# A linear-attention and feed-forward kernel on one core: the loop over eight tiles written out as 64 tiles

## Chip, core and metric

One core of one Trainium2 chip runs the whole program. The metric is device microseconds (us) from the first to the last instruction of a run and what lies around it; lower is better. The engines are TensorE (PE; its weight loads are listed as PEld), VectorE (DVE), ScalarE (ACT), GpSimd (POOL) and SyncE (SP, which issues the DMAs here).

## What is computed

```python
def reference(x, w_qkv, w_out, fc1_A, fc1_B, fc2_A, fc2_B, fc1_logits, fc2_logits):
    x = layernorm(x + attention(x, w_qkv, w_out))        # x: 8 x 1024 x 256, float32
    return layernorm(x + ffn(x, ...))

def attention(x, w_qkv, w_out):                          # 16 heads of 16
    q, k, v = split(x @ w_qkv)
    q, k = elu(rope(q) * SCALE) + 1, elu(rope(k) * SCALE) + 1
    # over positions t of a sequence, for every head:
    #   kv += outer(k[t], v[t]);  ks += k[t]
    #   out[t] = (q[t] @ kv) / max(q[t] . ks, 1e-6)
    return out @ w_out

def ffn(x, ...):
    # W1, W2: softmax-weighted sums of the 32 best of 64 low-rank products A[k] @ B[k]
    return gelu(x @ W1) @ W2
```

## The kernel before

The 8 x 1024 rows of x are 64 tiles of 128 rows, eight to a sequence. Attention runs first, tile by tile, and leaves its output in SBUF; then the feed-forward weights are composed out of 32 pairs of factors, and the feed-forward part runs over 16 groups of four tiles.

Each engine has its own hand-written program, and the engines meet by semaphores that only count up: "wait until the count is at least n" stands ahead of an instruction. There is no scheduler; the order on each engine is the order of the code. Attention is software-pipelined: `step(t)` of an engine works at once on several tiles, for instance on TensorE the projection of q and k for tile t+3 (`project_qk`, `split_product` at L847), the running sums of the keys (`add_keys`, L902), for tile t the projection of v, two transposes, the state (`add_to_state`, L889) and the scores (`scores`, L924), for tile t-1 the output from state and scores (`from_state` L936, `from_scores` L946), and for tile t-2 the output projection. TensorE's step begins with `add_keys` and ends with `scores`. VectorE masks the scores of tile t-1 in its step t (`mask_scores`, L676), one instruction per tile. ScalarE moves v out of PSUM into `v_parts` (L413); SyncE then copies halves of it from one half of the partitions to the other (`swap_v`, L276) and loads xT and x six tiles ahead (`next_tile`, L241 and L242). GpSimd does differences and sums in SBUF.

Steps -3 to 7 and 56 to 65 are written out by the generator with t as a plain number. The steps between stand in a hardware loop over i from 1 to 6, whose body holds eight steps; there t is a register expression, and so are the numbers waited for (n + 1 and the like) and the addresses with `bass.ds(t, 1)`:

```python
for t in range(first, UNROLL):
    step(t, t % UNROLL, None)
with engine.Fori(1, TILES // UNROLL - 1) as i:
    for u in range(UNROLL):
        step(UNROLL * i + u, u, i)
for t in range(TILES - UNROLL, last + 1):
    step(t, t % UNROLL, None)
```

All five engines run such a loop of their own. A sequence begins at each step with t % 8 == 0: there the state is cleared and not carried on, and step 1 of a sequence takes one half less from the state.

Of the kernel before, what the change touches and what calls it, by code (L numbers as in the profile page):

```python
# [16 lines left out]
TILES = BATCH * SEQ // P  # L17
TILES_PER_SEQ = SEQ // P
# [11 lines left out]
XRING = 8  # L30
UNROLL = TILES_PER_SEQ
KRING = 4
# [17 lines left out]
def build_program(nc, xT, x, w_qkv, w_out, consts, tri, rope_table, logits, factors, out):  # L50
    with ExitStack() as ctx:
# [148 lines left out]

        def tile_loop(engine, step, first=-3, last=TILES + 1):

            for t in range(first, UNROLL):
                step(t, t % UNROLL, None)
            with engine.Fori(1, TILES // UNROLL - 1) as i:
                for u in range(UNROLL):
                    step(UNROLL * i + u, u, i)
            for t in range(TILES - UNROLL, last + 1):
                step(t, t % UNROLL, None)

        def has(t, shift):

            return 0 <= t + shift < TILES if isinstance(t, int) else True

        def loads_of(t, u, i, shift):

            return (t + shift) // 2 + 1 if i is None else UNROLL // 2 * i + (u + shift) // 2 + 1

        def at(t, least):

            return t >= least if isinstance(t, int) else True

# [14 lines left out]
        def _(sp):  # L237
            tokens = x.rearrange("(t p) d -> t p d", p=P)

            def load_tile(t, p):  # L240
                sp.dma_start(xT_in[:, p, :], xT[bass.ds(t, 1)].rearrange("a p c -> (a p) c")).then_inc(s_xin[p], 16)  # L241
                sp.dma_start(flat(stream[:, bass.ds(t, 1), :]), tokens[bass.ds(t, 1)].rearrange("a p c -> (a p) c"))\  # L242
                    .then_inc(s_res[p], 16)
# [33 lines left out]

            def step(t, u, i):
                if has(t, 0):
                    swap_v(t, u % 2)  # L280
                if has(t, 6):
                    next_tile(t + 6, u % 2)

# [7 lines left out]

            tile_loop(sp, step, first=-2, last=TILES - 1)
            with sp.Fori(1, ROUNDS) as r:
# [33 lines left out]
        def _(pool):  # L327
# [36 lines left out]
            def add_y(n, p, loads):  # L364
                pool.wait_ge(s_res[p], 16 * loads)
                pool.wait_ge(y_used, n + 1)
                row = flat(stream[:, bass.ds(n, 1), :])
                nc.gpsimd.tensor_tensor(row, y_sb[:], row, ALU.add).then_inc(y_added, 1)  # L368

            def step(t, u, i):  # L370
                if has(t, -2):
                    split_o(t - 2)
                if has(t, 4):
                    split_x(t + 4, (u + 4) % XRING)
                if has(t, 0):
                    sum_q(t, u % 2)
                if has(t, 2):
                    split_k(t + 2, (u + 2) % KRING)
                if has(t, 3):
                    rope_sum(t + 3)  # L380
                if has(t, -2):
                    add_y(t - 2, u % 2, loads_of(t, u, i, -2))

# [3 lines left out]
            split_x(0, 0)  # L387
            tile_loop(pool, step)

# [10 lines left out]
        def _(act):  # L400
# [76 lines left out]

            def step(t, u, i):
                if has(t, 2):
                    features(t + 2)  # L480
                if has(t, 4):
                    split_x(t + 4, (u + 4) % XRING, loads_of(t, u, i, 4))
                if has(t, -1):
                    spread_v(t - 1, (u - 1) % 2)
                if has(t, 0):
                    move_q(t)
                    move_v(t, u % 2)
                    move_k(t)
                if has(t, 2):
                    split_k(t + 2, (u + 2) % KRING)  # L490
                if has(t, -2):
                    move_y(t - 2)
                if has(t, -1):
                    move_o(t - 1)
# [15 lines left out]
            act.wait_ge(zeroed, 3)  # L510
            tile_loop(act, step)

# [60 lines left out]
        def _(dve):  # L573
# [24 lines left out]

            def rope_part(n, u, sine):

                position = u % TILES_PER_SEQ
                table = rope_tab[:, position:position + 1, sine * HD:(sine + 1) * HD].broadcast_to([P, 2 * HEADS, HD])\
                    .rearrange("p h (a c) -> p h a c", a=2)
                qk = b_qk.rearrange("p (h a c) -> p h a c", a=2, c=HD // 2)
                to = (rope_sin if sine else rope_cos).rearrange("p (h a c) -> p h a c", a=2, c=HD // 2)
                return nc.vector.tensor_tensor(to, qk[:, :, ::-1, :] if sine else qk, table, ALU.mult)  # L606

            def rope_cosine(n, u):

                dve.wait_ge(qk_ready, n + 1)  # L610
                if at(n, 1):

                    dve.wait_ge(roped_ready, n)
                rope_part(n, u, 0)

            def rope_sine(n, u):

                rope_part(n, u, 1).then_inc(qk_used, 1)

# [16 lines left out]

            def carry(t, u):
                if at(t, 1):

                    dve.wait_ge(state_ready, 2 * t)  # L640
                if u % TILES_PER_SEQ == 0:
                    nc.vector.memset(b_state, 0.0).then_inc(carry_ready, 1)
                else:
                    mask_state(u % 2, 0).then_inc(carry_ready, 1)

# [22 lines left out]
            def layer_norm1(n):  # L668

                dve.wait_ge(y_added, n + 1)  # L670
                nc.vector.bn_stats(flat(stats1[:, bass.ds(n, 1), :]), flat(stream[:, bass.ds(n, 1), :])).then_inc(stats1_ready, 1)

# [7 lines left out]

            def normalise_q(n, u):

                q = q_norm[:, u % 2, :]
                heads = q.rearrange("p (h c) -> p h c", c=HD)
# [14 lines left out]

            def step(t, u, i):  # L700
                if has(t, 0):
                    carry(t, u)
                if has(t, -1):
                    mask_scores(t - 1)
                if has(t, 1):
                    normalise_q(t + 1, (u + 1) % UNROLL)
                    if (u + 2) % TILES_PER_SEQ == 0:
                        nc.vector.memset(b_ksum, 0.0).then_inc(ksum_zeroed, 1)
                if has(t, 2):
                    finish_features(t + 2, (u + 2) % KRING)  # L710
                if has(t, 3):
                    rope_cosine(t + 3, (u + 3) % UNROLL)
                if has(t, 0):
                    dve.wait_ge(state_ready, 2 * t + 1)
                    mask_state(u % 2, 1).then_inc(mid_ready, 1)
                if has(t, 3):
                    rope_sine(t + 3, (u + 3) % UNROLL)
                if has(t, -3):
                    layer_norm1(t - 3)

            nc.vector.memset(b_acc, 0.0).then_inc(acc_zeroed, 1)
            step(-3, -3 % UNROLL, None)

# [7 lines left out]
            for fc in range(2):  # L731
# [4 lines left out]
                .then_inc(factor_w_ready, 1)  # L736
            tile_loop(dve, step, first=-2)

# [101 lines left out]
        def _(pe):  # L840
# [108 lines left out]

            def step(t, u, i):  # L950
                parity = u % 2
                if has(t, 0):

                    pe.wait_ge(carry_ready, t + 1)
                    pe.wait_ge(ksum_used, t + 1)
                    if (u + 1) % TILES_PER_SEQ:
                        add_keys(1, parity)
                if has(t, 1):
                    running_sum(t + 1, 1 - parity)
                if has(t, 3):  # L960
                    project_qk(t + 3, (u + 3) % XRING)
                if has(t, 0):
                    if at(t, 1):

                        pe.wait_ge(scores_masked, t)
                    pe.wait_ge(qnorm_ready, t + 1)
                    transpose(b_qT, q_norm[:, parity, :]).then_inc(qT_psum, 1)
                    project_v(t, u % XRING)
                    transpose_k(t, u % KRING)
                if has(t, -2):  # L970
                    output_projection(t - 2)
                if has(t, -1):
# [3 lines left out]
                    if at(t, 2):  # L976

                        pe.wait_ge(o_used, t - 1)
                    from_state(1 - parity, u % TILES_PER_SEQ == 1)
                if has(t, 0):  # L980

                    pe.wait_ge(v_used, t + 1)
                    if has(t, 1):
                        pe.wait_ge(ksum_used, t + 2)
                    if (u + 2) % TILES_PER_SEQ == 0:

                        pe.wait_ge(ksum_zeroed, t // TILES_PER_SEQ + 1 if i is None else i + 1)
                    add_to_state(0, parity, u % KRING)
                if has(t, -1):
# [4 lines left out]
                if has(t, 0):  # L994

                    pe.wait_ge(mid_ready, t + 1)
                    add_to_state(1, parity, u % KRING)

# [6 lines left out]
            pe.wait_ge(w_low, KT)  # L1005
            step(-3, -3 % UNROLL, None)

# [11 lines left out]
            pe.wait_ge(acc_zeroed, 1)  # L1019
            tile_loop(pe, step, first=-2)  # L1020

# [140 lines left out]
```

## Time and profile before

| | us |
|---|---|
| median of 3 runs | 979.43 |
| runs | 975.53, 979.43, 979.5 |
| profiled execution, its time | 972.85 |
| span in that execution | 971.0 |
| TensorE busy (matmul) | 890.1 (92%) |
| VectorE busy | 672.1 (69%) |
| ScalarE busy | 558.2 (57%) |
| GpSimd busy | 344.9 (36%) |

The times of stretches and instructions below come from the one profiled execution, counted in us from the span's start. A line such as "L902" is a line of the kernel before. An engine's idle time is given with what ended it ("releaser"); "issue" means that the profile shows nothing that it waited for. Matmul times are modelled by the profile, so starts are surer than ends.

### The profile page before, as it was taken

What the parts mean: (1) busy time and instruction counts of PE and PEld (TensorE: products, weight loads), DVE (VectorE), ACT (ScalarE), POOL (GpSimd) and SP (SyncE); (2) the same over time, 40 slices, a digit from 0 to 9 for tenths busy, and PEclk for the clock granted to TensorE, in tenths of its full rate; (3) what the DMA queues carried; (4) which work ended last, traced back from release to release, by engine and by line L of the source; (5) the groups of instructions that cost most, each with busy time, mean ns of one, the idle gap of its engine ahead of it and who ended that gap; (6) DMA issues with size and microseconds to landing.
All of it is one profiled execution on the core that took longest, in us unless ns stands there. A gap on an engine that the chain in (4) does not pass through costs nothing.

```text
span 971.0 us, 36095 instructions
## 1 busy us (share of the span) xinstructions
PE 890.1 (92%) x14264; PEld 764.9 (79%) x14264; DVE 672.1 (69%) x1505; ACT 558.2 (57%) x1294; POOL 344.9 (36%) x408
## 2 busy tenths in 40 slices
PE   3899979989798897999879999999999999999996
PEld 2788868878687786888767898888888888888885
DVE  5788868868688685888656666666666666666664
ACT  3687767857677676778745556333333333444441
POOL 3677757757577575777550000000000000000000
PEclk9999989989999898999989999999999999999998
DMA  6422212212122121221139891111111111111101
GB/s 175 108 56 66 66 41 67 57 47 68 43 62 68 38 68 39 66 66 45 25 96 229 222 228 35 44 43 43 43 51 57 43 43 43 43 43 43 43 23 44
DMA packets 45668, 66.33 MB, mean 68 GB/s; under 512 B 5732, under 2 KB 39140, under 8 KB 45540
## 3 DMA queue, kind: packets, MB, share of 16 engines
q1 hardware_dynamic: 45540, 64.36, 23.4%
q8 instruction: 112, 1.84, 0.8%
q14 instruction: 16, 0.13, 0.0%
HBM read 39.18 MB, written 8.39 MB: 49 GB/s over the span
## 4 chain that ended last, share of the span: by engine, by line
issue 63%; POOL 16%; ACT 14%; PE 3%; DMA 1%; DVE 1%; POOLq 1%; ACTq 0%; SPq 0%; DVEq 0%
POOL scratch L334 7%; POOL qT L354 4%; ACT v_pairs L425 4%; ACT scratch L440 4%; POOL w_hl L345 3%; ACT qT_heads L471 2%; ACT w_hl L406 2%; PE psum L847 2%; ACT qT_heads L470 1%; PE psum L924 1%; POOL stream L368 1%; DMA slot<-w_qkv 0%; DMA xT_in<-xT 0%; POOL split_store L362 0%; PE psum L946 0%
## 5 line engine op out<-in xcount | busy, mean ns | idle before, releaser
L847 PE MATMUL psum<-wqkv_hl,w_hl 128*128 128x512 f32 (+1 forms) x1536 | 354.9, 380 | 16.6 <-DVE wqkv_hl L594 9.3
L847 PEld LDWEIGHTS psum<-wqkv_hl,w_hl 128*128 128x128 f32 x1536 | 268.0, 194 | 67.2 <-issue 20.2
L561 ACT ACTIVATE split_store<-psum 128x512 fp32r<-128x512 f32 x128 | 76.8, 600 | 203.2 <-PE psum L847 203.1
L1100 PE MATMUL psum<-w_hl,split_store 128*128 128x512 f32 x512 | 179.6, 396 | 0.0
L396 POOL TENSOR_TENSOR rstd<-var,exponent 128x4 f32<-128x4 f32 x16 | 16.1, 1007 | 440.4 <-DVE var L665 440.4
L1102 PE MATMUL psum<-w_hl,split_store 128*128 128x256 f32 x512 | 142.2, 278 | 0.0
L815 DVE TENSOR_TENSOR split_store<-scratch,split_store 128x512 fp32r<-128x512 f32 x128 | 88.6, 692 | 60.9 <-ACT scratch L565 60.7
L1100 PEld LDWEIGHTS psum<-w_hl,split_store 128*128 128x128 f32 x512 | 96.2, 188 | 21.6
L1037 PE MATMUL psum<-split_store 128*128 128x256 f32 (+1 forms) x576 | 94.6, 327 | 4.7 <-DVE split_store L751 4.7
L1102 PEld LDWEIGHTS psum<-w_hl,split_store 128*128 128x128 f32 x512 | 96.3, 188 | 0.0
L1037 PEld LDWEIGHTS psum<-split_store 128*128 128x128 f32 x576 | 83.2, 194 | 15.9 <-DVE split_store L751 4.9
L676 DVE TENSOR_TENSOR scores_sb<-psum,const_sb 128x1024 f32<-128x1024 f32 x64 | 78.4, 1225 | 20.2 <-PE psum L924 20.2
L606 DVE TENSOR_TENSOR scratch<-psum,rope_tab 128x512 f32<-128x512 f32 x128 | 86.9, 681 | 5.1 <-PE psum L847 4.8
L440 ACT ACTIVATE scratch<-scratch 128x512 f32<-128x512 f32 x64 | 40.5, 633 | 82.0 <-POOL scratch L334 82.0
L334 POOL TENSOR_TENSOR scratch<-scratch 128x512 f32<-128x512 f32 x64 | 82.2, 1285 | 10.2 <-DVE scratch L606 10.0
L902 PE MATMUL psum<-w_hl 128*128 128x256 f32 x240 | 48.9, 322 | 31.1 <-issue 28.0
L565 ACT ACTIVATE scratch<-psum 128x512 f32<-128x512 f32 x128 | 76.2, 595 | 0.0
L354 POOL TENSOR_TENSOR qT<-qT_heads 128x256 f32<-128x256 f32 x64 | 46.6, 729 | 82.4 <-ACT qT_heads L471 82.4
L824 DVE TENSOR_TENSOR stream<-psum,stream 128x256 f32 (+1 forms) x64 | 27.2, 425 | 59.7 <-PE psum L1102 58.5
L339 POOL TENSOR_TENSOR w_hl<-xT_in,w_hl 128x256 fp32r<-128x256 f32 x64 | 52.8, 825 | 35.6 <-ACT w_hl L406 35.6
L633 DVE TENSOR_TENSOR state_sb<-psum,const_sb 128x64 f32<-128x64 f32 x120 | 26.1, 217 | 56.3 <-PE psum L889 56.0
L902 PEld LDWEIGHTS psum<-w_hl 128*128 128x128 f32 x240 | 35.1, 201 | 36.8 <-issue 29.2
(97 smaller groups left out, 1547.0 us busy)
## 6 DMA issues: line engine op xcount, KB each, us to landing
slot<-factors SPq DMA_DIRECT2D x64, 320.0 KB, 4.4
xT_in<-xT SPq DMA_DIRECT2D x64, 128.0 KB, 3.0
stream<-x SPq DMA_DIRECT2D x64, 128.0 KB, 2.8
v_parts<-v_parts SPq DMA_DIRECT2D x128, 64.0 KB, 2.0
scratch<-stream SPq DMA_DIRECT2D x16, 512.0 KB, 2.9
out<-stream SPq DMA_DIRECT2D x16, 512.0 KB, 2.9
slot<-w_qkv SPq DMA_DIRECT2D x2, 384.0 KB, 3.9
slot<-w_out SPq DMA_DIRECT2D x1, 256.0 KB, 4.3
```

The source lines that it names most:

```text
L334: nc.gpsimd.tensor_tensor(roped, rope_cos, rope_sin, ALU.add).then_inc(roped_ready, 1)
L354: nc.gpsimd.tensor_tensor(qT[:, p], qT_heads[:, :, 0, :], qT_heads[:, :, 1, :], ALU.add).then_inc(qT_summed, 1)
L440: copy(feat_relu, roped, ACT.Relu).then_inc(relu_done, 1)
L561: copy(hT_hl[:, 0, f, :], bank[f % RING], ACT.Gelu_apprx_tanh)
L606: return nc.vector.tensor_tensor(to, qk[:, :, ::-1, :] if sine else qk, table, ALU.mult)
L676: nc.vector.tensor_tensor(scores_sb[:], b_scores[:, :, 0:4 * HALF].rearrange("p r (h q) -> p r h q", h=4), const("score_mask").unsqueeze(1 ...
L815: nc.vector.tensor_tensor(hT_hl[:, 1, f, :], gelu_out[:, f % 2], hT_hl[:, 0, f, :].bitcast(F32), ALU.subtract).then_inc(h_low, 1)
L847: product = mm(to, left[a], right[b], start=start and first and i == 0, stop=(last and i == 2) or not start, skip_group_check=not start)
L902: last = mm(b_ksum, tri_r[:, which], k_hl[:, p, i], start=False, stop=True, skip_group_check=True)
L1037: last = mm(to, part[a][:, left], part[b][:, right], start=start and i == 0, stop=True, skip_group_check=True)
L1100: mm(to.rearrange("p (a n) -> p a n", a=2), high, w2_hl[:, :, f, :], start=(f == 0), stop=True, skip_group_check=True)
L1102: last = mm(to[:, DIM:2 * DIM], low, w2_hl[:, 0, f, :], start=False, stop=True, skip_group_check=True)
```

## The change

The loop over i is gone. `tile_steps` calls `step(t)` for every t from -3 (or -2) to 65 at generation time, so that all 64 tiles stand in each engine's program as straight code; t is a number everywhere, the waits are against constants, and the addresses in `stream`, `stats1`, x and xT are constants too. `has`, `at` and `loads_of` are reduced to their cases for numbers, and the arguments u and i go away. The instructions of a step, their order, their buffers and the DMAs are the same. The loops of the feed-forward part stay.

```diff
-        def tile_loop(engine, step, first=-3, last=TILES + 1):
-
-            for t in range(first, UNROLL):
-                step(t, t % UNROLL, None)
-            with engine.Fori(1, TILES // UNROLL - 1) as i:
-                for u in range(UNROLL):
-                    step(UNROLL * i + u, u, i)
-            for t in range(TILES - UNROLL, last + 1):
-                step(t, t % UNROLL, None)
+        def tile_steps(step, first=-3, last=TILES + 1):
+
+            for t in range(first, last + 1):
+                step(t)
 
         def has(t, shift):
-
-            return 0 <= t + shift < TILES if isinstance(t, int) else True
+            return 0 <= t + shift < TILES
...
-                sp.dma_start(xT_in[:, p, :], xT[bass.ds(t, 1)].rearrange("a p c -> (a p) c")).then_inc(s_xin[p], 16)
+                sp.dma_start(xT_in[:, p, :], xT[t]).then_inc(s_xin[p], 16)
...
-                row = flat(stream[:, bass.ds(n, 1), :])
+                row = stream[:, n, :]
...
-            def step(t, u, i):
-                parity = u % 2
+            def step(t):
+                parity = t % 2
                 if has(t, 0):
 
                     pe.wait_ge(carry_ready, t + 1)
                     pe.wait_ge(ksum_used, t + 1)
-                    if (u + 1) % TILES_PER_SEQ:
+                    if (t + 1) % TILES_PER_SEQ:
                         add_keys(1, parity)
...
-            tile_loop(pe, step, first=-2)
+            tile_steps(step, first=-2)
```

## Rows read from the trace of the kernel before

**Rows 1.** The page: busy time, instruction queues, chain of waits

```profile
PE 890.1 (92%) x14264; PEld 764.9 (79%) x14264; DVE 672.1 (69%) x1505; ACT 558.2 (57%) x1294; POOL 344.9 (36%) x408
...
q8 instruction: 112, 1.84, 0.8%
q14 instruction: 16, 0.13, 0.0%
...
issue 63%; POOL 16%; ACT 14%; PE 3%; DMA 1%; DVE 1%; POOLq 1%; ACTq 0%; SPq 0%; DVEq 0%
```

**Rows 2.** Stretches: length, busy (instructions) of PE PEld DVE ACT POOL, clock, DMA, GB/s

```profile
33.20:79.70 46.50, 43.63 (x1279) 38.32 (x1279) 38.79 (x76) 37.18 (x97) 32.19 (x40) 1.00 0.24 64
79.70:133.60 53.90, 51.20 (x1470) 44.67 (x1470) 44.83 (x90) 42.95 (x112) 39.69 (x49) 1.00 0.23 63
133.60:194.10 60.50, 52.97 (x1470) 46.05 (x1470) 44.61 (x90) 42.98 (x112) 39.51 (x49) 0.94 0.21 56
...
487.30:971.00 483.70, 468.36 (x2572) 398.44 (x2572) 309.05 (x769) 211.36 (x397) 29.24 (x21) 0.99 0.25 73
...
138.60:142.40 3.80, 3.79 (x12) 3.11 (x13) 2.21 (x6) 0.00 (x0) 0.00 (x0) 0.50 0.02 4
```

**Rows 3.** VectorE's timeline: start, duration, instruction, idle before; masks of the scores

```profile
33.21 1.23 DVE L676 TENSOR_TENSOR scores_sb<-psum,const_sb 128x1024 f32<-128x1024 f32 x1 [0.54 <-PE psum L924]
...
79.71 1.23 DVE L676 TENSOR_TENSOR scores_sb<-psum,const_sb 128x1024 f32<-128x1024 f32 x1 [0.21 <-PE psum L924]
...
93.13 1.22 DVE L676 TENSOR_TENSOR scores_sb<-psum,const_sb 128x1024 f32<-128x1024 f32 x1 [0.21 <-PE psum L924]
...
133.55 1.23 DVE L676 TENSOR_TENSOR scores_sb<-psum,const_sb 128x1024 f32<-128x1024 f32 x1 [0.25 <-PE psum L924]
...
153.36 1.23 DVE L676 TENSOR_TENSOR scores_sb<-psum,const_sb 128x1024 f32<-128x1024 f32 x1 [0.21 <-PE psum L924]
...
375.65 1.23 DVE L676 TENSOR_TENSOR scores_sb<-psum,const_sb 128x1024 f32<-128x1024 f32 x1 [0.21 <-PE psum L924]
...
395.42 1.23 DVE L676 TENSOR_TENSOR scores_sb<-psum,const_sb 128x1024 f32<-128x1024 f32 x1 [0.21 <-PE psum L924]
...
435.99 1.23 DVE L676 TENSOR_TENSOR scores_sb<-psum,const_sb 128x1024 f32<-128x1024 f32 x1 [0.21 <-PE psum L924]
```

**Rows 4.** TensorE's timeline in the loop, idle before in brackets

```profile
86.63 0.38 PE L924 MATMUL psum<-qT_heads,kT 32*64 32x64 f32 x17 [0.38 <-issue]
...
120.83 1.57 PE L847 MATMUL psum<-wqkv_hl,w_hl 128*128 128x512 f32 x6
...
132.56 0.95 PE L924 MATMUL psum<-qT_heads,kT 32*64 32x64 f32 x64
138.61 1.19 PE L902 MATMUL psum<-w_hl 128*128 128x256 f32 x4 [5.10 <-issue]
139.60 2.76 PE L847 MATMUL psum<-wqkv_hl,w_hl 128*128 128x512 f32 x6
...
356.03 1.65 PE L847 MATMUL psum<-wqkv_hl,w_hl 128*128 128x512 f32 x6 [0.97 <-issue]
...
380.41 1.20 PE L902 MATMUL psum<-w_hl 128*128 128x256 f32 x4 [4.80 <-issue]
```

**Rows 5.** TensorE's waits, 79.7 to 436: us in total, times, longest us

```profile
PE psum L902 <- issue: 28.0, 11, 5.1
...
PE psum L847 <- issue: 6.0, 11, 1.0
...
PE psum L924 <- issue: 0.8, 3, 0.4
```

**Rows 6.** Waits in the straight steps, 33.2 to 79.7

```profile
PE psum L889 <- ACT v_parts L413: 2.8, 7, 1.2
...
PEld psum L924 <- issue: 0.2, 1, 0.2
```

**Rows 7.** SyncE's DMA queue, its waits, 79.7 to 436

```profile
SPq L276 <- ACT v_parts L413: 225.0, 48, 10.6
```

More of the change, by code:

```diff
@@ L30 @@
 XRING = 8
-UNROLL = TILES_PER_SEQ
 KRING = 4
@@ L199, in build_program, with loads_of, at @@
         block = ctx.enter_context(nc.Block())
-        def tile_loop(engine, step, first=-3, last=TILES + 1):
-            for t in range(first, UNROLL):
-                step(t, t % UNROLL, None)
-            with engine.Fori(1, TILES // UNROLL - 1) as i:
-                for u in range(UNROLL):
-                    step(UNROLL * i + u, u, i)
-            for t in range(TILES - UNROLL, last + 1):
-                step(t, t % UNROLL, None)
-        def has(t, shift):
-            return 0 <= t + shift < TILES if isinstance(t, int) else True
[L215 to L221, printed above, removed]
+        def tile_steps(step, first=-3, last=TILES + 1):
+            for t in range(first, last + 1):
+                step(t)
+        def has(t, shift):
+            return 0 <= t + shift < TILES
+        def loads_of(n):
+            return n // 2 + 1
+        def at(n, least):
+            return n >= least
         def group_loop(engine, step):
@@ L240, in load_tile @@
             def load_tile(t, p):
-                sp.dma_start(xT_in[:, p, :], xT[bass.ds(t, 1)].rearrange("a p c -> (a p) c")).then_inc(s_xin[p], 16)
-                sp.dma_start(flat(stream[:, bass.ds(t, 1), :]), tokens[bass.ds(t, 1)].rearrange("a p c -> (a p) c"))\
+                sp.dma_start(xT_in[:, p, :], xT[t]).then_inc(s_xin[p], 16)
+                sp.dma_start(stream[:, t, :], tokens[t])\
                     .then_inc(s_res[p], 16)
@@ L276, in swap_v @@
                     sp.dma_start(v_parts[to, p, 1, :], v_parts[rows, p, 2 * half, :]).then_inc(v_swapped, 16)
-            def step(t, u, i):
+            def step(t):
                 if has(t, 0):
-                    swap_v(t, u % 2)
+                    swap_v(t, t % 2)
                 if has(t, 6):
-                    next_tile(t + 6, u % 2)
+                    next_tile(t + 6, t % 2)
             next_tile(2, 0)
@@ L290, in _ @@
                 gather(0, s, s, True)
-            tile_loop(sp, step, first=-2, last=TILES - 1)
+            tile_steps(step, first=-2, last=TILES - 1)
             with sp.Fori(1, ROUNDS) as r:
@@ L366, in add_y, with step @@
                 pool.wait_ge(y_used, n + 1)
-                row = flat(stream[:, bass.ds(n, 1), :])
+                row = stream[:, n, :]
                 nc.gpsimd.tensor_tensor(row, y_sb[:], row, ALU.add).then_inc(y_added, 1)
-            def step(t, u, i):
+            def step(t):
                 if has(t, -2):
@@ L373, in step @@
                 if has(t, 4):
-                    split_x(t + 4, (u + 4) % XRING)
+                    split_x(t + 4, (t + 4) % XRING)
                 if has(t, 0):
-                    sum_q(t, u % 2)
+                    sum_q(t, t % 2)
                 if has(t, 2):
-                    split_k(t + 2, (u + 2) % KRING)
+                    split_k(t + 2, (t + 2) % KRING)
                 if has(t, 3):
@@ L381, in step @@
                 if has(t, -2):
-                    add_y(t - 2, u % 2, loads_of(t, u, i, -2))
+                    add_y(t - 2, t % 2, loads_of(t - 2))
             nc.gpsimd.memset(v_pairs[:], 0.0).then_inc(zeroed, 1)
@@ L387, in _ @@
             split_x(0, 0)
-            tile_loop(pool, step)
+            tile_steps(step)
             pool.wait_ge(var1_ready, 1)
@@ L476, in move_k, with step @@
                 copy(kT[:], b_kT.rearrange("p (k n) -> p k n", k=KT), ACT.Copy).then_inc(kT_ready, 1)
-            def step(t, u, i):
+            def step(t):
                 if has(t, 2):
@@ L481, in step @@
                 if has(t, 4):
-                    split_x(t + 4, (u + 4) % XRING, loads_of(t, u, i, 4))
+                    split_x(t + 4, (t + 4) % XRING, loads_of(t + 4))
                 if has(t, -1):
-                    spread_v(t - 1, (u - 1) % 2)
+                    spread_v(t - 1, (t - 1) % 2)
                 if has(t, 0):
                     move_q(t)
-                    move_v(t, u % 2)
+                    move_v(t, t % 2)
                     move_k(t)
                 if has(t, 2):
-                    split_k(t + 2, (u + 2) % KRING)
+                    split_k(t + 2, (t + 2) % KRING)
                 if has(t, -2):
@@ L510, in _ @@
             act.wait_ge(zeroed, 3)
-            tile_loop(act, step)
+            tile_steps(step)
             def move_x1T(g, first_bank):
@@ L597, in _, with rope_part @@
             dve.wait_ge(s_const, 16)
-            def rope_part(n, u, sine):
-                position = u % TILES_PER_SEQ
+            def rope_part(n, sine):
+                position = n % TILES_PER_SEQ
                 table = rope_tab[:, position:position + 1, sine * HD:(sine + 1) * HD].broadcast_to([P, 2 * HEADS, HD])\
@@ L606, in rope_part, with rope_cosine @@
                 return nc.vector.tensor_tensor(to, qk[:, :, ::-1, :] if sine else qk, table, ALU.mult)
-            def rope_cosine(n, u):
+            def rope_cosine(n):
                 dve.wait_ge(qk_ready, n + 1)
@@ L613, in rope_cosine, with rope_sine @@
                     dve.wait_ge(roped_ready, n)
-                rope_part(n, u, 0)
-            def rope_sine(n, u):
-                rope_part(n, u, 1).then_inc(qk_used, 1)
+                rope_part(n, 0)
+            def rope_sine(n):
+                rope_part(n, 1).then_inc(qk_used, 1)
             def finish_features(n, slot):
@@ L635, in mask_state, with carry @@
                     const("head_mask").unsqueeze(1).broadcast_to([P, KT, PAIR]), ALU.mult)
-            def carry(t, u):
+            def carry(t):
                 if at(t, 1):
                     dve.wait_ge(state_ready, 2 * t)
-                if u % TILES_PER_SEQ == 0:
+                if t % TILES_PER_SEQ == 0:
                     nc.vector.memset(b_state, 0.0).then_inc(carry_ready, 1)
                 else:
-                    mask_state(u % 2, 0).then_inc(carry_ready, 1)
+                    mask_state(t % 2, 0).then_inc(carry_ready, 1)
             def fence(semaphore, value):
@@ L670, in layer_norm1 @@
                 dve.wait_ge(y_added, n + 1)
-                nc.vector.bn_stats(flat(stats1[:, bass.ds(n, 1), :]), flat(stream[:, bass.ds(n, 1), :])).then_inc(stats1_ready, 1)
+                nc.vector.bn_stats(stats1[:, n, :], stream[:, n, :]).then_inc(stats1_ready, 1)
             def mask_scores(n):
@@ L679, in mask_scores, with normalise_q @@
                     ALU.mult).then_inc(scores_masked, 1)
-            def normalise_q(n, u):
-                q = q_norm[:, u % 2, :]
+            def normalise_q(n):
+                q = q_norm[:, n % 2, :]
                 heads = q.rearrange("p (h c) -> p h c", c=HD)
@@ L698, in normalise_q, with step @@
                                                op0=ALU.min, op1=ALU.mult).then_inc(qnorm_ready, 1)
-            def step(t, u, i):
+            def step(t):
                 if has(t, 0):
-                    carry(t, u)
+                    carry(t)
                 if has(t, -1):
@@ L705, in step @@
                 if has(t, 1):
-                    normalise_q(t + 1, (u + 1) % UNROLL)
-                    if (u + 2) % TILES_PER_SEQ == 0:
+                    normalise_q(t + 1)
+                    if (t + 2) % TILES_PER_SEQ == 0:
                         nc.vector.memset(b_ksum, 0.0).then_inc(ksum_zeroed, 1)
                 if has(t, 2):
-                    finish_features(t + 2, (u + 2) % KRING)
+                    finish_features(t + 2, (t + 2) % KRING)
                 if has(t, 3):
-                    rope_cosine(t + 3, (u + 3) % UNROLL)
+                    rope_cosine(t + 3)
                 if has(t, 0):
                     dve.wait_ge(state_ready, 2 * t + 1)
-                    mask_state(u % 2, 1).then_inc(mid_ready, 1)
+                    mask_state(t % 2, 1).then_inc(mid_ready, 1)
                 if has(t, 3):
-                    rope_sine(t + 3, (u + 3) % UNROLL)
+                    rope_sine(t + 3)
                 if has(t, -3):
@@ L721, in _ @@
             nc.vector.memset(b_acc, 0.0).then_inc(acc_zeroed, 1)
-            step(-3, -3 % UNROLL, None)
+            step(-3)
             dve.wait_ge(w_high, KT + 1)
@@ L736, in _ @@
                 .then_inc(factor_w_ready, 1)
-            tile_loop(dve, step, first=-2)
+            tile_steps(step, first=-2)
             def split_factors(fc, n, s):
@@ L948, in from_scores, with step @@
                 last.then_inc(o_ready, 1)
-            def step(t, u, i):
-                parity = u % 2
+            def step(t):
+                parity = t % 2
                 if has(t, 0):
@@ L960, in step @@
                 if has(t, 3):
-                    project_qk(t + 3, (u + 3) % XRING)
+                    project_qk(t + 3, (t + 3) % XRING)
                 if has(t, 0):
@@ L967, in step @@
                     transpose(b_qT, q_norm[:, parity, :]).then_inc(qT_psum, 1)
-                    project_v(t, u % XRING)
-                    transpose_k(t, u % KRING)
+                    project_v(t, t % XRING)
+                    transpose_k(t, t % KRING)
                 if has(t, -2):
@@ L978, in step @@
                         pe.wait_ge(o_used, t - 1)
-                    from_state(1 - parity, u % TILES_PER_SEQ == 1)
+                    from_state(1 - parity, t % TILES_PER_SEQ == 1)
                 if has(t, 0):
@@ L984, in step @@
                         pe.wait_ge(ksum_used, t + 2)
-                    if (u + 2) % TILES_PER_SEQ == 0:
-                        pe.wait_ge(ksum_zeroed, t // TILES_PER_SEQ + 1 if i is None else i + 1)
-                    add_to_state(0, parity, u % KRING)
+                    if (t + 2) % TILES_PER_SEQ == 0:
+                        pe.wait_ge(ksum_zeroed, t // TILES_PER_SEQ + 1)
+                    add_to_state(0, parity, t % KRING)
                 if has(t, -1):
@@ L996, in step @@
                     pe.wait_ge(mid_ready, t + 1)
-                    add_to_state(1, parity, u % KRING)
+                    add_to_state(1, parity, t % KRING)
                     pe.wait_ge(kT_ready, t + 1)
@@ L1005, in _ @@
             pe.wait_ge(w_low, KT)
-            step(-3, -3 % UNROLL, None)
+            step(-3)
             pe.wait_ge(s_const, 16)
@@ L1019, in _ @@
             pe.wait_ge(acc_zeroed, 1)
-            tile_loop(pe, step, first=-2)
+            tile_steps(step, first=-2)
             def add_pair(fc, n, s, first):
```

## The prediction

> **What bounds the kernel now.** I read the page first: TensorE is busy 92% of the 971.0 us span, ahead of every other engine [rows 1]. The page's chain of waits puts most of its length down to "issue", time for which the profile names no releaser, so I went on to the stages. Attention ends near 487 us and the feed-forward part takes the other 484 us; the change touches only the first [rows 2].
>
> Inside attention, one instruction gives a clock tick per tile: VectorE's masking of the scores, once for each of the 64 tiles. Its starts [rows 3] show two kinds of code side by side in the same run. Steps 1 to 8 are already written out straight, with constants: from 33.21 to 79.71, seven steps, 46.50 us, **6.643 us a step**. Then the loop runs 48 tiles (six passes over eight): from 79.71 to 435.99, 356.28 us, 7.42 us a step. At the straight pace 48 steps are 318.9 us, so the loop costs **37.4 us** over straight code.
>
> Where it lies: five times, once at each jump back, a step and its successor take far too long: 133.55 to 153.36, 194.10 to 214.07, 254.71 to 273.36, 314.52 to 334.19, 375.65 to 395.42 (of the five, the first and the last are shown) [rows 3]. Together 97.87 us against ten steps at 6.643, 66.43: **31.4 us at the edges**, 6.3 each. The other 38 steps lose the remaining 6.0 us.
>
> The timeline of TensorE says what an edge is [rows 4]. The scores of the last tile end at 133.5; the next instruction, a key sum (L902), starts at 138.61 after 5.10 us of idle that ended by "issue": no semaphore released it. The other four are alike; the five idles (5.10, 4.60, 4.39, 4.88, 4.80; first and last are shown) make 23.8 us. VectorE and ScalarE at that time wait for TensorE. Afterwards the six matmuls of the 512-column projection take 2.76 us instead of 1.57, the array having fallen from its 2.4 GHz level to 1.2 while it stood: the granted clock is 0.50 from 138.6 to 142.4; a pass with an edge has 0.94 on the mean, a pass or stretch without one 1.00 [rows 2]. Idle 23.8 and the slow restart make the 31.4.
>
> That it is code and not data shows in the page: the instruction queue q8 moved 1.84 MB in 112 packets, 16.4 KB each, and TensorE executed 14,264 matmuls and as many weight loads, 28,528 instructions [rows 1]. That is 64 bytes for each one executed, loop passes included. So TensorE's loop body (1,470 matmuls and 1,470 loads [rows 2] and some waits, about 3,000 instructions, 12 packets) is fetched again on every pass; a jump back finds its target absent.
>
> **The change part by part.**
>
> *The five jumps back* disappear: minus 31.4 us. Nothing late takes their place at once: what the tiles there wait for is TensorE, and the code it then runs is that of steps 1 to 8.
>
> *Smaller stalls inside a pass.* Besides the five edges, TensorE's waits in the loop hold 20 that ended by "issue": 28.0, 6.0 and 0.8 us in 25 instances, less 23.8 for the edges, leaves 11.0 us, up to 1.0 each [rows 5]. They come at the same places in every pass, in the middle of the scores or just behind them (86.63, 356.03 [rows 4]); the first of these stands between two matmuls of one group, 47 of 64 done, where no semaphore is waited for. The scores and their neighbours are hundreds of tiny matmuls; a packet of 256 instructions used up there is gone before the next is in. TensorE waits about 0.4 us a step for ScalarE's copy of v anyway (2.8 us in seven steps [rows 6]), so of 11.0 us only the 6.0 above reach the cadence: **0.30 us a stall**. Straight code has packets too, so these do not vanish by rule. Bounds: none, as in steps 1 to 8, where no "issue" wait of more than 0.2 us stands; and, at the other end, one in every second step at the largest idle here outside an edge, 0.97 us, less the 0.4 cover: 24 x 0.57, 14 us. My value: in straight code a step is about 375 instructions, one and a half packets, never exactly, so packet ends creep through the step from tile to tile and jump at each sequence's short first tile, where the loop put them at the same places in each pass. The places that stalled span about 60 instructions around the end of the scores, and the packet ends of two steps lie about 128 apart: stalled half of the time, one per two steps. That is about 12 in 48 steps, 13 with the edges of that window, at 0.30: **4 us** stay of the 6.0.
>
> On this point the Trainium skill (Runtime: NRT & Kernel Launch, section "Instruction fetch mechanics") says that the sequencer streams long code by itself, that crossing a block is mostly hidden, and that a taken branch out of its window stalls. The edges agree with the last; the 20 small idles, up to 0.97 us, do not quite agree with "hidden". By that rule the full 37.4 would come back, by the rows 33.4.
>
> *Register work.* Waits against a register's value, addresses made from a register (stream, stats1, xT and x) and the loop's branch go on all engines. Priced at nothing beyond the above, because the 6.643 us is measured on code without them. What hides SyncE's now: it waits 225 us in 48 steps for ScalarE's v, 4.7 us a step [rows 7]; on the others they stand ahead of waits for TensorE. Without that cover they would show as a slower ordinary step, and they would then already be in the 6.0.
>
> *Semaphores, buffers, order, DMAs*: the same instructions in the same order, so none is queued behind a new wait. Each step issues the same transfers; the DMA engines are about 20 to 24% busy in either kind of step [rows 2].
>
> *Code of the other four engines.* They kept their loop bodies on chip: queue q14 moved 0.13 MB in 16 packets for the whole kernel [rows 1]. Now 40 more static steps must be streamed. A straight step has 30 compute instructions on VectorE, ScalarE and GpSimd (76, 97 and 40 in seven [rows 2]) and 4 DMA issues; with as many waits again at most 68. So 1,360 to 2,720 instructions, at 128 per 8.2 KB packet 11 to 21 more, 16 in the middle. Price: nothing, as in the straight stretch, whose only "issue" waits are TensorE's of 0.2 us [rows 6]; at the other end an edge's 5.10 us each. I take nothing: a packet of these feeds several steps, so it is needed long after it can be asked for.
>
> *Feed-forward part*: 483.7 us, the same code, moved earlier. TensorE is 97% busy there at clock 0.99 [rows 2].
>
> **Sum**: 37.4 - 4 = 33.4 us. The profiled execution took 972.85 us (span 971.0 and 1.85 around it), which gives 939.4. The runs shown have a median of 979.43, 6.6 above it and outside its reach (975.53 to 979.5). Carried whole, that gives 946.0. Part may be the same edges at a longer fetch, so I take one us off: **945**.
>
> **Rivals.**
>
> *All of it comes back*: no stall in the straight code: 979.4 - 37.4 = 942. For: the straight steps 1 to 8, without one; against: they cover only a few positions of the packet ends.
>
> *Stalls get denser*: the 14 us bound: 979.4 - 37.4 + 14 = 956. For: a packet end that creeps can meet a worse place than the loop's; against: steps 1 to 8.
>
> *Slower: the other engines starve.* Sixteen added packets on VectorE, ScalarE, GpSimd and SyncE, each stopping its engine and, through the semaphores of the same step, TensorE. It decides from 37.4 / 16 = 2.3 us a packet; at an edge's 5.10 us it is 82 us, so 979.4 + 44 = 1,024. Against: [rows 6]; those engines have packets in the straight stretches already. By the Trainium skill (the same page and section) most engines hold a quarter of the code that TensorE holds, which speaks for this rival; no run here shows it.
>
> *The change doesn't remove the stall*: the long step belongs to the start of a sequence (state cleared, key sum cleared) and not to the jump. Then only the 6.0 could go: 973 to 979. Against: steps 8 and 9, at 79.71 to 93.13, cross the same boundary without a jump back and take 13.42 us for the two [rows 3].
>
> **How the numbers follow.** Forecast with about half of the positions stalled 0.68; all comes back 0.14; denser 0.12; slower 0.03; not the jump 0.03. Half a per cent is 4.9 us, about what a measurement of this kernel can tell from no change. The first three are faster, 0.94; the last splits to same, with 0.03; slower 0.03. Low end: 972.85 - 37.4 = 935, with a us for the edges' spread, 934; high end 956 of the denser case and one more for the spread, 957. The likeliest case alone spans 939 to 949.
>
> **What would show it.** The mask's start every 6.6 to 6.8 us from step 1 to 61, none over 8; no idle over 2 us before L902; granted clock 1.00 throughout attention; single idles of 0.3 to 1 us by "issue" that wander from one place to another; q8 nearly unchanged at 107 to 112 packets, q14 grown by 11 to 21; attention over near 454 us, 484 us behind it. I am wrong if an idle of several us stays at every eighth tile, if VectorE, ScalarE or GpSimd show "issue" waits of a us and more, or if the feed-forward part is over 2 us off its 484.

## The result

The changed kernel takes 943.05 us (median of 4 runs, 942.7 to 945.6) against 977.95 us before (4 runs, 975.53 to 979.5): a ratio of 0.9648, interval 0.9627 to 0.9669, 34.9 us. The profiled execution spans 940.9 us against 971.0.

The page after; compare [rows 1]:

```profile
PE 881.6 (94%) x14264; PEld 758.7 (81%) x14264; DVE 671.0 (71%) x1505; ACT 557.1 (59%) x1294; POOL 346.5 (37%) x408
...
q8 instruction: 101, 1.65, 0.8%
q14 instruction: 31, 0.25, 0.1%
```

Every engine runs the same instructions. TensorE is busy 8.5 us less (fewer of its matmuls at half clock). Its code (queue q8) came in 11 packets fewer, that of the other engines (q14) in 15 more. The stretches after, in the columns of [rows 2]: steps 1 to 8, the 48 steps that were the loop, the last steps, the feed-forward part:

```profile
33.20:79.70 46.50, 43.48 (x1287) 38.22 (x1278) 38.09 (x76) 36.52 (x95) 32.26 (x40) 1.00 0.24 63
79.70:405.00 325.30, 307.22 (x8904) 269.79 (x8897) 269.02 (x537) 258.30 (x676) 240.59 (x291) 1.00 0.23 63
405.00:456.00 51.00, 46.56 (x1416) 40.92 (x1419) 36.99 (x76) 38.40 (x102) 31.50 (x41) 1.00 0.15 40
456.00:941.00 485.00, 469.14 (x2636) 398.74 (x2618) 309.06 (x769) 211.33 (x397) 29.39 (x21) 0.99 0.25 73
```

The granted clock is 1.00 from 33 to 456 us, where a pass with an edge (the long step at a jump back) had 0.94. The masks of the scores (VectorE's timeline, L668 now; the first, the 8th and 9th, the two around the longest step, the 56th and the last), against [rows 3]:

```profile
34.15 1.22 DVE L668 TENSOR_TENSOR scores_sb<-psum,const_sb 128x1024 f32<-128x1024 f32 x1 [0.54 <-PE psum L916]
...
80.78 1.23 DVE L668 TENSOR_TENSOR scores_sb<-psum,const_sb 128x1024 f32<-128x1024 f32 x1 [0.21 <-PE psum L916]
88.27 1.23 DVE L668 TENSOR_TENSOR scores_sb<-psum,const_sb 128x1024 f32<-128x1024 f32 x1 [1.05 <-PE psum L916]
...
294.83 1.23 DVE L668 TENSOR_TENSOR scores_sb<-psum,const_sb 128x1024 f32<-128x1024 f32 x1 [0.22 <-PE psum L916]
302.93 1.22 DVE L668 TENSOR_TENSOR scores_sb<-psum,const_sb 128x1024 f32<-128x1024 f32 x1 [1.79 <-PE psum L916]
...
405.08 1.23 DVE L668 TENSOR_TENSOR scores_sb<-psum,const_sb 128x1024 f32<-128x1024 f32 x1 [1.51 <-PE psum L916]
...
456.70 1.23 DVE L668 TENSOR_TENSOR scores_sb<-psum,const_sb 128x1024 f32<-128x1024 f32 x1 [1.50 <-PE psum L916]
```

From step 8 to step 56 it is 324.30 us where it was 356.28: 32.0 us less, 5.4 above 48 steps at 6.643. The rest of the span gives back 1.9 us: the first mask comes 0.94 us later (34.15 against 33.21), the rest of attention and the feed-forward part are 0.9 us longer. No step is over 8.1 us; the five edges of 12.5 to 13.8 us are gone. What stays are single idles inside the code (TensorE's timeline, idle before in brackets):

```profile
300.40 0.86 PE L916 MATMUL psum<-qT_heads,kT 32*64 32x64 f32 x58
302.55 0.34 PE L916 MATMUL psum<-qT_heads,kT 32*64 32x64 f32 x6 [1.29 <-issue]
302.81 0.74 PE L894 MATMUL psum<-w_hl 128*128 128x256 f32 x4
...
363.06 0.39 PE L916 MATMUL psum<-qT_heads,kT 32*64 32x64 f32 x18 [1.16 <-issue]
...
404.71 0.33 PE L916 MATMUL psum<-qT_heads,kT 32*64 32x64 f32 x4 [1.00 <-issue]
```

and their sum in the waits of 79.7 to 405 (us in total, times, longest), against [rows 5]:

```profile
PE psum L881 <- ACT v_parts L405: 9.0, 30, 0.5
...
PE psum L916 <- issue: 7.2, 9, 1.3
...
PE psum L839 <- issue: 1.0, 2, 0.5
```

No other engine has a wait on "issue" there. Each of these 11 idles lies at one kind of place. Counted in TensorE's compiled program, which is 25,857 instructions of 64 bytes, the 1.65 MB that q8 moved, all of them end at the same remainder of 256, give or take two instructions: a packet of 256 instructions (16.4 KB) is used up and the next begins.

The trace also times the packets of q8. All 11 idles end 1.2 to 1.5 us after a packet has landed, and the 20 small ones of the kernel before do too (1.2 to 1.6 us). At its five jumps back, two packets start within 1.5 us of the end of the scores, and TensorE resumes 1.7 to 2.1 us after the second has landed. So both kinds of idle are waits for code.

### The profile page after: what moved, and what is told of

Its sections match the earlier page's. It is cut to its first block, busy times and chain, and to the rows that moved or that the text cites. A ratio compares the mean times of both kernels' runs of the same rounds, so it can differ in the third digit from the quotient of the medians.

```text
span 940.9 us, 35190 instructions
## 1 busy us (share of the span) xinstructions
PE 881.6 (94%) x14264; PEld 758.7 (81%) x14264; DVE 671.0 (71%) x1505; ACT 557.1 (59%) x1294; POOL 346.5 (37%) x408
## 3 DMA queue, kind: packets, MB, share of 16 engines
q8 instruction: 101, 1.65, 0.8%
## 4 chain that ended last, share of the span: by engine, by line
issue 61%; POOL 16%; ACT 15%; PE 4%; DMA 1%; DVE 1%; POOLq 0%; SPq 0%; ACTq 0%; DVEq 0%
POOL scratch L326 8%; POOL qT L346 5%; ACT v_pairs L417 4%; ACT scratch L432 4%; POOL w_hl L337 4%; ACT qT_heads L463 3%; ACT w_hl L398 2%; PE psum L839 2%; ACT qT_heads L462 1%; PE psum L916 1%; DMA slot<-w_qkv 1%; DMA xT_in<-xT 1%; PE psum L938 0%; PE psum L881 0%; PE psum L894 0%
## 5 line engine op out<-in xcount | busy, mean ns | idle before, releaser
L839 PE MATMUL psum<-wqkv_hl,w_hl 128*128 128x512 f32 (+1 forms) x1536 | 346.9, 374 | 12.5 <-DVE wqkv_hl L586 10.0
L839 PEld LDWEIGHTS psum<-wqkv_hl,w_hl 128*128 128x128 f32 x1536 | 263.1, 190 | 59.3 <-issue 12.3
L668 DVE TENSOR_TENSOR scores_sb<-psum,const_sb 128x1024 f32<-128x1024 f32 x64 | 78.4, 1225 | 30.0 <-PE psum L916 30.0
L1029 PEld LDWEIGHTS psum<-split_store 128*128 128x128 f32 x576 | 83.1, 193 | 16.4 <-DVE split_store L743 5.3
L916 PE MATMUL psum<-qT_heads,kT 32*64 32x64 f32 x4096 | 63.3, 231 | 8.0 <-issue 7.5
L619 DVE SCALAR_TENSOR_TENSOR feat<-scratch 128x512 f32<-128x512 f32 x64 | 61.5, 961 | 3.0 <-ACT scratch L435 1.1
L916 PEld LDWEIGHTS psum<-qT_heads,kT 32*64 32x64 f32 x4096 | 52.2, 130 | 12.9 <-issue 10.1
```

The costliest lines, as they stand in the source:

```text
L668: nc.vector.tensor_tensor(scores_sb[:], b_scores[:, :, 0:4 * HALF].rearrange("p r (h q) -> p r h q", h=4), const("score_mask").unsqueeze(1 ...
L839: product = mm(to, left[a], right[b], start=start and first and i == 0, stop=(last and i == 2) or not start, skip_group_check=not start)
L916: last = mm(b_scores[odd * HALF:(odd + 1) * HALF, r, column:column + HALF], kT[rows, k, span], qT_heads[rows, k, odd, span], start=True, s ...
L1029: last = mm(to, part[a][:, left], part[b][:, right], start=start and i == 0, stop=True, skip_group_check=True)
```

## The experiments

**TensorE alone straight, and all but TensorE straight.** Two halves of the change.

```diff
-            tile_loop(pe, step, first=-2)
+            tile_steps(step, first=-2)      # e1: this engine only; e2: the four others only
```

> TensorE alone runs the 64 tiles as straight code; VectorE, ScalarE, GpSimd and SyncE keep the loop over eight tiles with its register waits. Theory (the jump back of TensorE's loop, whose code is not on chip): the five long idles go and nearly the whole gain is here, ratio 0.962 to 0.970 to the kernel before (941 to 949 us). Rival one (register work and register waits on all engines are the cost): TensorE's share alone, under half of the gain, 0.98 to 0.99. Rival two (each engine's own jump back stalls it): the edges stay at some us each, 0.975 to 0.995.

> The other half: VectorE, ScalarE, GpSimd and SyncE straight, TensorE keeps the loop. Theory (TensorE's jump back): five idles of 4.4 to 5.1 us stay in TensorE, ratio 0.997 to 1.003 (975 to 981 us). Rival one (register work): most of the gain, 0.97 to 0.98. Rival two (each engine's own jump back): 0.975 to 0.995.

e1: 942.75 us, ratio 0.9665 (0.9634 to 0.9697): the whole gain. e2: 979.36 us, 1.0006 (0.9986 to 1.0025): none. In e2 the five idles of TensorE stand where they stood (25.2 us together; the first and the last are shown):

```profile
139.19 1.19 PE L907 MATMUL psum<-w_hl 128*128 128x256 f32 x4 [5.13 <-issue]
...
384.94 1.19 PE L907 MATMUL psum<-w_hl 128*128 128x256 f32 x4 [5.33 <-issue]
```

and its page has the 31 packets of the other engines' longer code, at no cost:

```profile
q8 instruction: 112, 1.84, 0.8%
q14 instruction: 31, 0.25, 0.1%
```

Both rivals fall: at eight tiles a body, the register work and the jumps back of the other four engines cost nothing measurable (e2's interval leaves at most 2.5 us), and e1 has the whole gain with them in place.

**One pass, and three.** The loop with its registers stays on all engines; only the size of the body changes (the counts that are waited for follow it).

```diff
-            with engine.Fori(1, TILES // UNROLL - 1) as i:
-                for u in range(UNROLL):
-                    step(UNROLL * i + u, u, i)
+            with engine.Fori(0, (TILES - 2 * UNROLL) // BODY) as i:      # e3: BODY = 48; e4: 16
+                for u in range(UNROLL, UNROLL + BODY):
+                    step(BODY * i + u, u, i)
```

> All engines keep the loop with its registers, but its body holds 48 tiles and runs once: every register expression, wait against a register and register address stays, the jump back is not taken. Theory: no idle over 2 us before the key sums; ratio 0.962 to 0.970 (941 to 949 us), at most 6 us above the fully straight kernel for the register work and other places of the packet ends. Rival one (register work): 0.995 to 1.005, as before.

> The loop's body holds 16 tiles and runs three times, on all engines: two jumps back are left of five. Theory: two long idles of 4.4 to 5.1 us, 6.3 to 7.5 us of cadence each, over the straight kernel: 955 to 959 us, ratio 0.976 to 0.981. Rival one (register work): 0.995 to 1.005. Rival two (start of a sequence, not the jump): long steps at every eighth tile, five of them, 1.00.

e3: 944.35 us, 0.9668 (0.9649 to 0.9687), so all registers, register waits and register addresses are there and the gain too. Its 48 steps take 322.0 us (step 8 and step 56):

```profile
80.19 1.23 DVE L677 TENSOR_TENSOR scores_sb<-psum,const_sb 128x1024 f32<-128x1024 f32 x1 [0.21 <-PE psum L925]
...
402.19 1.23 DVE L677 TENSOR_TENSOR scores_sb<-psum,const_sb 128x1024 f32<-128x1024 f32 x1 [1.23 <-PE psum L925]
```

e4: 956.16 us, 0.9787 (0.9771 to 0.9803), in the range of the theory, and TensorE has exactly two long idles, at the two jumps:

```profile
193.01 0.71 PE L903 MATMUL psum<-w_hl 128*128 128x256 f32 x4 [3.92 <-issue]
...
306.22 0.95 PE L903 MATMUL psum<-w_hl 128*128 128x256 f32 x4 [4.32 <-issue]
```

Here the other engines stop too. At both jumps ScalarE and VectorE wait on "issue" for 2.2 to 2.7 us, which the kernel before, with half the body, does not show, and q14 moved 40 packets where the straight code has 31:

```profile
191.44 0.63 ACT L441 ACTIVATE scratch<-scratch 128x512 f32<-128x512 f32 x1 [2.67 <-issue]
```

```profile
190.90 0.11 DVE L643 MEMSET psum<- 128x64 f32 x1 [2.17 <-issue]
```

These idles end before TensorE's own, so what they would cost alone is not shown. That the jumps of the other engines are free holds for the body of eight tiles only.

Five jumps of TensorE, two, none: 978, 956, 944. The sequences begin at the same steps in all three, so their start is not the cause.

**Where the packets end.** The theory of the small idles makes a strong claim: the place of the packet ends within a step alone should set them. In e6 to e9 every TensorE step is padded to 384 instructions, one and a half packets. The padding is satisfied waits (`pad(n)` compiles to n instructions, each of which checks two counts that were reached long ago), and in the second tile of a sequence eight small matmuls into PSUM columns that nothing reads. So the packet ends, counted below in instructions from the start of a step, stay in place through attention. The kernels differ only in waits ahead of the first tiles.

```diff
+            def pad(n):
+                for _ in range(n):
+                    pe.wait_ge(w_high, KT)
+                    pe.wait_ge(w_low, KT)
...
                     project_qk(t + 3, (t + 3) % XRING)
                 if has(t, 0):
+                    pad(4 if (t + 1) % TILES_PER_SEQ else 8)      # e9: none at t = 0
...
                     from_state(1 - parity, t % TILES_PER_SEQ == 1)
+                    if t % TILES_PER_SEQ == 1:
+                        fill_state(1 - parity)
...
+            def fill_state(parity):
+                for k in range(KT):
+                    for r in range(4):
+                        rows = slice(r * PAIR, (r + 1) * PAIR)
+                        mm(b_o[rows, DIM + k * HALF:DIM + (k + 1) * HALF], state_sb[rows, parity, 1, k, :],
+                           qT[rows, parity, k, HALF:2 * HALF], start=False, stop=False, skip_group_check=True)
...
+            pad(123)                              # e6; e7: 63; e8: 35; e9: none
             step(-3)
```

> The changed kernel itself, again, beside the three that follow: 942 to 946 us, ratio 0.962 to 0.967; single idles of TensorE by issue at the same places in the code as in the first profile, at most 0.3 us longer or shorter in the sum of a stretch.

> Straight code in which satisfied waits (four more instructions in most steps) and, in the second tile of a sequence, eight small matmuls into unused PSUM columns make every TensorE step 384 instructions long, one and a half packets, so that packet ends stay where they are: 32, 160 and 288 instructions behind the start of a step, places at which no idle over 0.3 us was seen. Theory (the small idles are packet ends that come too soon behind one another in the scores): no issue idle over 0.3 us from step 2 on, 48 steps at 6.64 to 6.68, 4 to 5 us under the straight kernel, 937 to 941 us. Rival (the small idles are not tied to packet ends): within 1.5 us of the straight kernel, or slower by the added instructions.

> The same with 60 satisfied waits fewer ahead of the first tile: packet ends at 92, 220 and 348 of the step, the last in the scores, where idles of 0 to 0.8 us were seen. Theory: in between, an idle of 0 to 0.8 us in every second step, 939 to 946 us. Rival: the same time as with the ends at 32 within 1.5 us.

> The same with packet ends at 120, 248 and 376, the last four instructions ahead of the end of a step, where the longest idles were seen (1.1 to 1.4 us). Theory: an idle of about 1.2 us in every second step, some 0.8 of it in the cadence, 24 of them in 48 steps and 30 in all: 18 to 30 us above the kernel with the ends at 32, 955 to 970 us. Rival: the same time within 1.5 us.

| run | packet ends | us | ratio to before | step 8 to 56, us |
|---|---|---|---|---|
| e5, as changed | wander | 944.57 | 0.9652 (0.9632 to 0.9672) | 325.1 |
| e6 | 32, 160, 288 | 953.02 | 0.9731 (0.9713 to 0.975) | 321.3 |
| e7 | 92, 220, 348 | 947.28 | 0.9674 (0.9657 to 0.969) | 321.2 |
| e8 | 120, 248, 376 | 976.58 | 0.9967 (0.9947 to 0.9987) | 348.1 |

e8 bears the theory out in direction and misses its range upward (955 to 970 us): with the ends at 376, nearly the whole gain of the change is lost, without one jump. Its rival, the same time within 1.5 us, falls. Against e5 its time is 32.0 us longer; the 48 steps are 23.0 us of that, the waits ahead of the first tile 4.9. Against e6 the 48 steps take 26.8 us more, in 24 idles: 1.1 us of cadence each, where 0.8 was expected. TensorE's waits of 79.7 to 436 (25 idles, one of them ahead of the mask of step 8), and the masks of steps 8 and 56:

```profile
PE psum L916 <- issue: 29.5, 25, 1.7
```

```profile
88.27 1.23 DVE L668 TENSOR_TENSOR scores_sb<-psum,const_sb 128x1024 f32<-128x1024 f32 x1 [1.55 <-PE psum L916]
...
436.35 1.23 DVE L668 TENSOR_TENSOR scores_sb<-psum,const_sb 128x1024 f32<-128x1024 f32 x1 [1.47 <-PE psum L916]
```

All 25 idles end 1.2 to 1.5 us after a packet of q8 has landed, as in the changed kernel.

e5 is the changed kernel; its 48 steps took 0.8 us more than in the first profile, so 0.3 us was too tight. Of e6 and e7 the times missed the expectation, the cadence hardly (e6: 6.69 us a step, e7: 6.69). By its time alone e6 fits its rival ("slower by the added instructions"). e7's rival, e6's time within 1.5 us, can't be judged by the times, as e6 carries 60 waits more; over the 48 steps the two are alike, so e7 does not tell theory and rival apart. What decides is e8. The waits ahead of the first tile were not free: e6's second mask comes at 55.42, e5's at 40.44, 15.0 us for 123 waits (e7: 6.5 for 63, e8: 4.9 for 35). In e6's trace the row of waits takes 13.2 us of that, 0.107 each; the rest falls in the first tiles, where its granted clock is 0.51 (45 to 52 us) and e5's 1.00. Behind that, e6's attention is 412.9 us from the second to the last mask, e5's 416.7:

```profile
55.42 1.23 DVE L668 TENSOR_TENSOR scores_sb<-psum,const_sb 128x1024 f32<-128x1024 f32 x1 [0.54 <-PE psum L916]
...
468.33 1.23 DVE L668 TENSOR_TENSOR scores_sb<-psum,const_sb 128x1024 f32<-128x1024 f32 x1 [1.13 <-PE psum L916]
```

```profile
40.44 1.23 DVE L668 TENSOR_TENSOR scores_sb<-psum,const_sb 128x1024 f32<-128x1024 f32 x1 [0.54 <-PE psum L916]
...
457.14 1.23 DVE L668 TENSOR_TENSOR scores_sb<-psum,const_sb 128x1024 f32<-128x1024 f32 x1 [1.50 <-PE psum L916]
```

e6's "no idle over 0.3 us" did not hold either: idles of up to 0.8 us of its matmuls stayed in the scores, most of them within the 0.4 us that TensorE waits for v anyway.

**The better kernel.** The same without the waits ahead.

> Steps of 384 TensorE instructions with packet ends at 31, 159 and 287, and no added waits ahead of the first tile (the 123 of the kernel with the ends at 32 cost 15 us before its second mask; its attention behind that took 412.9 us against 416.7). Theory: the first masks as early as in the straight kernel, attention 3 to 4 us shorter: 939 to 943 us, 1 to 5 us under the straight kernel beside it. Rival: the added waits cost what the packet ends give: within 1 us or slower.

> The changed kernel beside it on the same chip: 942 to 946 us, ratio 0.962 to 0.967.

e9: 939.14 us (937.53 to 941.08), ratio 0.9624 (0.9607 to 0.9642); the changed kernel beside it 942.48, 0.9661 (0.9644 to 0.9677). So 3.3 us under the change: the two intervals nearly touch, and every run of e9 is under every run of the changed kernel beside it. The profiles say where: 48 steps in 319.05 us, the 318.9 of the pace of steps 1 to 8, and next to no idle of TensorE's matmuls by issue (waits of 79.7 to 400):

```profile
80.56 1.23 DVE L668 TENSOR_TENSOR scores_sb<-psum,const_sb 128x1024 f32<-128x1024 f32 x1 [0.21 <-PE psum L916]
...
399.61 1.23 DVE L668 TENSOR_TENSOR scores_sb<-psum,const_sb 128x1024 f32<-128x1024 f32 x1 [0.21 <-PE psum L916]
```

```profile
PE psum L916 <- issue: 0.9, 3, 0.4
```

## Why the prediction held, step by step

*The jumps back*, 31.4 us: right in cause and about right in size. The time follows the jumps of TensorE (five, two, none) and nothing else that e1 to e4 varied. Two jumps in e4 cost 956.2 less 943 to 944.5, about 6 us each; its two edges, two long steps each, read 5.7 and 5.8, the five of before 6.3 on the mean.

*The small idles*, 4 us predicted to stay, 5.4 measured: the mechanism was right, the term too small. Their number was about right, 11 against 13; each cost 0.49 us of cadence, not 0.30. In straight code they were longer (8.2 us in 11, [rows 5] 11.0 in 20) and fell more often inside the scores (9 of 11, against 3 of 20). Two of the signs were missed for it, narrowly: the longest step is 8.10 us, not under 8, and the longest idle 1.29, not 1. The bound of 14 us was no bound: it took the largest idle of the loop for the worst place. e8 has 24 of 1.19 us in its 48 steps and loses 29.0 us there against e9.

*The rule of the Trainium skill* (Runtime: NRT & Kernel Launch, section "Instruction fetch mechanics"), that crossing a block is mostly hidden: e9's ends are hidden (0.9 us of idle), e8's are not (29.5 us). The measurement decides: here it depends on where in the code a packet ends. The other rule that the Trainium skill has there, that a taken branch out of the window stalls, agrees with [rows 4] (4.8 and 5.1 us) and with e4 (3.9 and 4.3 us).

*Register work at nothing*: right, e3.

*The other engines' code at nothing*: right, 15 packets more where 16 were predicted, no "issue" wait on VectorE, ScalarE or GpSimd, and e2 at 1.0006.

*The feed-forward part unchanged*: within the 2 us allowed. From the last mask on it took 0.5 us more; the rest of attention took 0.5 more, and the start, which had no term, 0.94. So attention ends at 457, not 454.

*The count of q8's packets* missed: 101, not 107 to 112. The reading behind it, 64 bytes for each instruction executed, loop passes included, was a coincidence. 101 packets are the program once (25,857 instructions), and the feed-forward loop over the groups jumps back 12 times without being fetched again: no packet of q8 starts between 602 and 901 us. The kernel before, with six passes of its attention loop, runs through about as many (the later loops counted once), and its other 11 packets belong to the five jumps, about two each: e4, with two jumps, has 104. What was argued from it, that the attention loop is fetched anew, stands; the packets at each jump show it.

*The sum and the runs*: 33.4 us were predicted; the two profiled executions differ by 30.1, the medians by 34.9. The profiled execution of before was a quick one: later runs of the same kernel gave 973.1 to 982.2, mostly 976 to 981, and e2, whose TensorE program is the loop's, points to the reason in its profile: 48 steps in 362.2 us, not 356.3, with 25.2 us in the five long idles and 14.4 in the small ones, against 23.8 and 11.0. So, as far as one pair of profiles tells, the spread between runs sits in the same waits for code, and the 1 us taken off the median was in the right direction and too little. That 945 came within 2 us is in part luck: for the profiled execution 939.4 was forecast and 942.7 measured, 3.3 too few, and carried to the medians 946.0 against 943.05 is 2.9 too many.

## What to carry to other kernels

Look at a hand-written loop's long step: if the engine's idle ends by "issue", once at every jump back, and its granted clock sags behind it, count the body's instructions; a body of some 3,000 on TensorE paid 5 to 7 us a jump here, one of about 260 nothing. Written out, code is not free either: where many tiny matmuls use a packet of 256 instructions up quickly, its end can stop the engine, and a few satisfied waits that move the ends gained 3.3 us here (e9) and, with the ends elsewhere, lost 23 us in 48 steps (e8). A stretch of the same run that already has the new form gives the pace to expect, and its own idles tell what the pace leaves out.

## What was not expected of the hardware

The same 48 steps, instruction for instruction, took 29.0 us more with nothing but the place of their packet ends changed (e8 against e9). Satisfied waits on TensorE took 0.107 us each in a row ahead of the first tile, and nothing measurable as four behind a projection in each step (e9). The feed-forward loop jumps back 12 times, and the profile shows no idle of TensorE in it, its body of some 260 instructions being more than one packet (changed kernel, 580 to 890, one of TensorE's groups, idle in the last column; the others read 0.0 too):

```profile
L1092 PE MATMUL psum<-w_hl,split_store 128*128 128x512 f32 x433 | 151.9, 396 | 0.0
```

How many packets TensorE holds was not tried: no body between 260 and 3,000 instructions ran in a loop here. For ScalarE and VectorE the bodies of 184 and 153 instructions of the kernel before ran without a stop, those of 364 and 298 in e4 did not.
